# Expert steps of a decoder layer: 64 steps of one expert and 8 of two half blocks, with rows transposed by the loading DMA

### Which function is being tuned?

```
topv, topi = top_k(logits, 4);  w = softmax(topv)          # 4096 tokens, 16 experts
hidden  = gelu(einsum('bld,efd->blef', x, w1) + b1)        # 128 -> 512, per expert
exp_out = einsum('blef,edf->bled', hidden, w2) + b2        # 512 -> 128
fused   = sum_k w[k] * exp_out[topi[k]]
x = layernorm(x + fused)
```

### What does the change do?

The plan counts blocks of 128 rows. It fills 64 steps (`PAIRS`) with full pairs of blocks of one expert; the blocks that are left, at most 16 (`SINGLES`), go two by two into 8 mixed steps, whose halves have an expert each. There are 72 steps (`STEPS`) instead of 80. The plan takes 32 operations instead of 17. A step's rows are loaded by three DMAs instead of one: two that transpose a float16 half of 256 rows on the way into SBUF, and one for the two words of weight and destination. `turn` and `turned` are gone, and `down` follows `up` by two steps instead of three.

```diff
-STEPS = -(-(TOPK * TOKENS + E * (STEP - 1)) // STEP)
+PAIRS = TOPK * TOKENS // STEP
+SINGLES = E
+PLANNED = PAIRS + SINGLES
+STEPS = PAIRS + SINGLES // HALVES
...
-        xg = [take(HALVES, ROW_W) for _ in range(ROWS_RING)]
-        xgT = [take(STEP).bitcast(F16).rearrange("p (a b) -> p a b", a=2) for _ in range(2)]
+        xgT = [take(STEP).bitcast(F16).rearrange("p (a b) -> p a b", a=2) for _ in range(ROWS_RING)]
+        row_wd = [take(HALVES, ROW_W - D) for _ in range(ROWS_RING)]
...
+            def load_step(b, at):
+                for hl in range(2):
+                    halves = rows_dram[bass.ds(at, STEP), hl * D // 2:(hl + 1) * D // 2].bitcast(F16)
+                    sp.dma_start(xgT[b][:, hl, :], halves, transpose=True).then_inc(sem(f"xg_loaded{b}"), 16)
+                sp.dma_start(row_wd[b], rows_dram[bass.ds(at, STEP), W_COL:ROW_W].rearrange("(i p) w -> p i w", p=P)
+                             ).then_inc(sem(f"xg_loaded{b}"), 16)
...
-                    sp.dma_start(xg[b], rows_dram[bass.ds(at[b], STEP), :].rearrange("(i p) w -> p i w", p=P)
+                    load_step(b, at[b])
...
+            def load_singles(b0):
+                at = read_plan(step_row, PAIRS + HALVES * b0, ROWS_RING, SPE, E * REGION)
+                for n in range(ROWS_RING):
+                    b, i = b0 + n // HALVES, n % HALVES
...
+                    for hl in range(2):
+                        half = rows_dram[bass.ds(at[n], P), hl * D // 2:(hl + 1) * D // 2].bitcast(F16)
+                        sp.dma_start(xgT[b][:, hl, i * P:(i + 1) * P], half, transpose=True
+                                     ).then_inc(sem(f"xg_loaded{b}"), 16)
+                    sp.dma_start(row_wd[b][:, i, :], rows_dram[bass.ds(at[n], P), W_COL:ROW_W]
                                  ).then_inc(sem(f"xg_loaded{b}"), 16)
...
-            def turned(j, p):
-                dve.wait_ge(sem("rows_turned"), j + 1)
-                wait(dve, "up", 2 * (j - 1))
-                v.tensor_copy(xgT[p], turn_ps[p]).then_inc(sem("xgT"), 1)
...
             def step(j, b):
-                turned(j, b % 2)
+                if not isinstance(j, int) or 1 <= j <= STEPS:
+                    hid_first(j - 1, (b - 1) % ROWS_RING)
                 if not isinstance(j, int) or j >= 2:
-                    hid_first(j - 2, (b - 2) % ROWS_RING)
-                if not isinstance(j, int) or j >= 3:
-                    scaled(j - 3, (b - 3) % ROWS_RING)
-                if not isinstance(j, int) or j >= 2:
-                    hid_second(j - 2, (b - 2) % ROWS_RING)
+                    scaled(j - 2, (b - 2) % ROWS_RING)
+                if not isinstance(j, int) or 1 <= j <= STEPS:
+                    hid_second(j - 1, (b - 1) % ROWS_RING)
...
-            def turn(j, p, b):
-
-                pe.wait_ge(sem(f"xg_loaded{b}"), 16 // ROWS_RING * (j - b) + 16)
-                wait(pe, "xgT", j - 1)
-                for hl in range(2):
-                    for i in range(HALVES):
-                        ins = nc.tensor.transpose(turn_ps[p][:, hl, i * P:(i + 1) * P],
-                                                  xg[b][:, i, hl * D // 2:(hl + 1) * D // 2].bitcast(F16),
-                                                  ident16[:, :])
-                ins.then_inc(sem("rows_turned"), 1)
-
-            def up(j, p, ex):
-                wait(pe, "xgT", j + 1)
+            def up(j, b, ex):
+                p = b % 2
+                pe.wait_ge(sem(f"xg_loaded{b}"), 48 // ROWS_RING * (j - b) + 48)
...
-                    ins = three(ps, wh, wl, xgT[p][:, 0, :], xgT[p][:, 1, :])
+                    ins = three(ps, wh, wl, xgT[b][:, 0, :], xgT[b][:, 1, :])
...
+            def up_mixed(j, b, ex):
...
+                    for n in range(HALVES):
+                        at = (f % 2) * STEP + n * P
+                        half = slice(n * P, (n + 1) * P)
+                        wh = w1_hi[:, bass.ds(ex[n], 1), f, :].rearrange("p e m -> p (e m)")
+                        wl = w1_lo[:, bass.ds(ex[n], 1), f, :].rearrange("p e m -> p (e m)")
+                        ins = three(banks[2 + 2 * p + f // 2][:, at:at + P], wh, wl,
+                                    xgT[b][:, 0, half], xgT[b][:, 1, half])
...
-            BACK = 3
+            BACK = 2
...
                 for b in range(ROWS_RING):
-                    turn(ROWS_RING * i + b, b % 2, b)
-                    if not peeled or b >= 1:
-                        up(ROWS_RING * i + b - 1, (b - 1) % 2, ex[back + b - 1])
+                    up(ROWS_RING * i + b, b, ex[back + b])
                     if not peeled or b >= BACK:
                         down(ROWS_RING * i + b - BACK, (b - BACK) % ROWS_RING, ex[back + b - BACK])
```

More of the change, by code:

```diff
@@ L54 @@
 HALVES = STEP // P
-STEPS = -(-(TOPK * TOKENS + E * (STEP - 1)) // STEP)
+PAIRS = TOPK * TOKENS // STEP
+SINGLES = E
+PLANNED = PAIRS + SINGLES
+STEPS = PAIRS + SINGLES // HALVES
 ROWS_RING, Y_RING, HID_RING = 8, 4, 4
 PART_BUFS = 4
-STEPS += -STEPS % ROWS_RING
 REGION = TOKENS + STEP
-MULTIPLES = TOKENS // STEP
+MULTIPLES = TOKENS // P
 ROW_W = 130
@@ L68 @@
 N_SCALED = 8
-PADS_PLANNED, N_PLAN = 3, 17
+PADS_PLANNED, N_PLAN = 3, 32
 WORD = 4
-WORDS = STEPS // WORD
+WORDS = PLANNED // WORD
 def decoder_layer(nc, x, xT, ctxT, in_wT, conv_w, conv_b, norm_w, out_wT, dt_bias, a_log, d_param,
@@ L119, in decoder_layer @@
         multiples = sb("multiples", [1, MULTIPLES])
-        step_no = sb("step_no", [1, STEPS])
+        step_no = sb("step_no", [1, PLANNED])
         nibble = sb("nibble", [1, WORDS, WORD])
@@ L214, in decoder_layer @@
         before_e = take(E, E)[0:1, :, :]
-        done = take(STEPS, E)[0:1, :, :]
+        done = take(PLANNED, E)[0:1, :, :]
+        n_blocks = take(E)[0:1, :]
+        n_pairs = take(E)[0:1, :]
+        pairs_upto = take(E + 1)[0:1, :]
+        n_taken = take(E + 1)[0:1, :]
+        n_singles = take(E)[0:1, :]
+        last_single = take(E)[0:1, :]
+        per_pair = take(E)[0:1, :]
+        per_single = take(E)[0:1, :]
+        row_base = take(PLANNED)[0:1, :]
         used["at"] = 0
@@ L270, in decoder_layer @@
         cnt = sb("cnt", [1, E])
[L271 to L276, removed]
+        step_ef = sb("step_ef", [1, PLANNED])
+        row_f = sb("row_f", [1, PLANNED])
+        step_row = sb("step_row", [1, PLANNED], I32)
         step_words = sb("step_words", [1, WORDS], I32)
@@ L281, in decoder_layer @@
         banks = [bank(f"bank{n}") for n in range(8)]
-        turn_ps = [banks[p][:, 0:STEP].bitcast(F16).rearrange("p (a b) -> p a b", a=2) for p in range(2)]
         front, segs, mids = banks[0:2], banks[2:4], banks[4:6]
@@ L439, in load_rows @@
                         sp.wait_ge(sem(f"parts_sent{q}"), 16 * HALVES * n)
-                    sp.dma_start(xg[b], rows_dram[bass.ds(at[b], STEP), :].rearrange("(i p) w -> p i w", p=P)
+                    load_step(b, at[b])
+            load_rows(0)
+            with sp.Fori(1, PAIRS // ROWS_RING) as i:
+                load_rows(ROWS_RING * i)
+            def load_singles(b0):
+                at = read_plan(step_row, PAIRS + HALVES * b0, ROWS_RING, SPE, E * REGION)
+                for n in range(ROWS_RING):
+                    b, i = b0 + n // HALVES, n % HALVES
+                    if i == 0:
+                        sp.wait_ge(sem(f"parts_sent{b % Y_RING}"), 16 * HALVES * ((PAIRS - ROWS_RING + b) // Y_RING + 1))
+                    for hl in range(2):
[3 more added lines that the diff above has]
+                    sp.dma_start(row_wd[b][:, i, :], rows_dram[bass.ds(at[n], P), W_COL:ROW_W]
                                  ).then_inc(sem(f"xg_loaded{b}"), 16)
-            load_rows(0)
-            with sp.Fori(1, STEPS // ROWS_RING) as i:
-                load_rows(ROWS_RING * i)
+            for b0 in range(0, ROWS_RING, ROWS_RING // HALVES):
+                load_singles(b0)
             parts_v = parts_dram.rearrange("(g p n) d -> g p (n d)", p=P, n=GT * TOPK)
@@ L492, in _ @@
                       allow_small_or_imprecise_dtypes=True).then_inc(c, 1)
-            pool.iota(multiples[:, :], [[STEP, MULTIPLES]], base=0, channel_multiplier=0,
+            pool.iota(multiples[:, :], [[P, MULTIPLES]], base=0, channel_multiplier=0,
                       allow_small_or_imprecise_dtypes=True).then_inc(c, 1)
-            pool.iota(step_no[:, :], [[1, STEPS]], base=0, channel_multiplier=0,
+            pool.iota(step_no[:, :], [[1, PLANNED]], base=0, channel_multiplier=0,
                       allow_small_or_imprecise_dtypes=True).then_inc(c, 1)
@@ L588, in send_parts @@
                 for i in range(HALVES):
-                    dst = xg[b][:, i, DST_COL:DST_COL + 1].bitcast(U32)
+                    dst = row_wd[b][:, i, 1:2].bitcast(U32)
                     pool.indirect_dma_start(parts_dram, bass.IndirectOffsetOnAxis(ap=dst, axis=0),
@@ L760, in gelus, with gelus_mixed @@
                                        ).then_inc(sem("hid_high"), 1)
+            def gelus_mixed(j, b, ex):
```

(116 more changed lines are left out.)

### What did one profiled run look like?

The page is one execution under the profiler, slowest core; times in us unless marked ns, Lnnn a source line. Parts: engine busy times, 40 slices in busy tenths (PEclk is TensorE's granted clock), DMA queues, the critical chain, the costliest instruction groups (busy, mean ns, idle before and its releaser), DMA issues. The chain is left out here.

```text
span 672.1 us, 17394 instructions
## 1 busy us (share of the span) xinstructions
PE 560.5 (83%) x5131; PEld 480.0 (71%) x5132; DVE 458.6 (68%) x1217; ACT 357.0 (53%) x802; POOL 390.0 (58%) x430
## 2 busy tenths in 40 slices
PE   3999999999999999954206999999999999996642
PEld 3878888787778787843105898898898898896210
DVE  1854677777878787863724787787787787775465
ACT  0445565655656564632205666676676666763023
POOL 5233145868686868667770665565565657657122
PEclk9999999999999999975557999999999999999676
DMA  7012122323232313122392322232222323331872
GB/s 262 17 56 58 49 73 76 101 80 100 78 102 72 110 58 94 45 90 83 94 144 70 84 68 81 73 81 75 75 79 79 86 66 82 91 117 66 316 235 75
DMA packets 60598, 62.84 MB, mean 93 GB/s; under 512 B 14026, under 2 KB 47442, under 8 KB 59409
## 3 DMA queue, kind: packets, MB, share of 16 engines
q1 hardware_dynamic: 43586, 39.67, 20.9%
q0 software_dynamic: 9280, 17.08, 8.2%
q10 hardware_dynamic: 7696, 5.66, 3.2%
HBM read 38.99 MB, written 25.46 MB: 96 GB/s over the span
## 5 line engine op out<-in xcount | busy, mean ns | idle before, releaser
L590 POOL DMA_INDIRECT parts_dram<-arena x160 | 159.5, 997 | 110.2 <-issue 60.5
L753 ACT ACTIVATE arena<-bank,b_s 128x256 f32<-128x256 f32 x320 | 132.4, 466 | 73.2 <-DVE arena L1145 61.4
L571 POOL DMA_INDIRECT rows_dram<-rows,pos x128 | 130.0, 1016 | 60.4 <-issue 35.4
L1477 PE MATMUL bank<-w,arena 128*128 x640 | 123.0, 220 | 1.8 <-DVE arena L1145 1.8
L1478 PE MATMUL bank<-w,arena 128*128 x640 | 122.3, 220 | 0.0
L1479 PE MATMUL bank<-w,arena 128*128 x640 | 121.8, 219 | 0.0
L1231 PE MATMUL bank<-arena,w_hi 128*128 128x256 f16 x320 | 87.7, 274 | 0.9 <-ACT arena L753 0.3
L1232 PE MATMUL bank<-arena,w_lo 128*128 128x256 f16 x320 | 87.6, 274 | 0.0
L1233 PE MATMUL bank<-arena,w_hi 128*128 128x256 f16 x320 | 87.6, 274 | 0.0
L1154 DVE TENSOR_TENSOR arena<-bank,arena 128x256 f32<-128x256 f32 x80 | 33.9, 424 | 61.1 <-PE bank L1479 61.1
L1477 PEld LDWEIGHTS bank<-w,arena 128*128 128x128 f16 x640 | 62.5, 98 | 7.0 <-issue 4.4
(11 more groups left out here) (225 smaller groups left out, 1331.1 us busy)
## 6 DMA issues: line engine op xcount, KB each, us to landing
arena<-rows_dram SPq DMA_DIRECT2D x80, 130.0 KB, 2.2
arena<-parts_dram SPq DMA_DIRECT2D x8, 1024.0 KB, 7.3
w_stage<-in_w1T_dram SPq DMA_DIRECT2D x16, 256.0 KB, 3.9
w_stage<-in_w2T_dram SPq DMA_DIRECT2D x16, 256.0 KB, 3.1
parts_dram<-arena POOLq DMA_INDIRECT x160
arena<-in_xT_dram SPq DMA_DIRECT2D x4, 512.0 KB, 6.8
xT_g<-in_xT_dram SPq DMA_DIRECT2D x8, 256.0 KB, 3.7
arena<-in_x_dram SPq DMA_DIRECT2D x8, 256.0 KB, 3.1
```

The source lines that it names most:

```text
L571: pool.indirect_dma_start(rows_dram, bass.IndirectOffsetOnAxis(ap=pos[p][:, n:n + 1], axis=0), rows[p][:, t, k, :], None).then_inc(sem(f"r ...
L590: pool.indirect_dma_start(parts_dram, bass.IndirectOffsetOnAxis(ap=dst, axis=0), y_s[b % Y_RING][:, i, :], None, bounds_check=limit, oob_i ...
L753: act.activation(hid[p][:, f, :], hb[:, (f % 2) * STEP:(f % 2 + 1) * STEP], ACT.Gelu, bias=b1_s[:, bass.ds(ex, 1), f:f + 1].rearrange("p e ...
L1477: mm(ps, h[:, f, 1, rows_of_i], w2[:, 0, :], start=(f == 0), stop=False)
```

### How long did it take before?

| | |
|---|---|
| median of 3 runs | 672.57 us (669.96 to 673.99) |
| the profiled execution: time / span of the profile | 674.03 us / 672.1 us |
| TensorE: matmuls / weight loads busy | 560.5 us (83%) / 480.0 us (71%) |
| VectorE, ScalarE, GpSimd busy | 458.6 us, 357.0 us, 390.0 us |
| first transposition of the expert steps starts | 357.7 us |
| last sums of the layer | up to the end of the span |

### Faster or slower?

The kernel now needs 3.7% more time.

The changed kernel takes 695.03 us (median of 4 runs, 693.97 to 697.87) against 671.27 us for the kernel before: ratio 1.0369, 95% interval 1.0329 to 1.0409. The forecast was 634 us.

A forecast was written before the change was run, and what follows sets the result against it. TensorE was taken to bound the expert steps: 190 us for 64 steps plus some 25 for eight mixed ones, 215 instead of 255, 40 less; with the first load perhaps 2 us later, 634 us, range 624 to 725.

The forecast's parts named there:

- TensorE is the limit, and the transposes off it are worth 1.8 us per iteration: Expert steps: TensorE busy 97 of 100 us; without transposes an eight-step iteration falls from 25.5 to 23.7 us, 64 steps to 190.
- The load hides behind 2.8 us of TensorE: Mixed and single-expert steps' loads: at 32 ns per run, 1.5 us of sixteen DMA engines per step plus 0.3 for stores, hidden.
- The adverse case that was named: Expert-step loads: transposed runs cost about 100 ns, a step about 4 us, 72 steps 290 us, end 705 us; slower overall 0.36.
- The forecast's sentence: Transposing loads: 1309 ns per 128x128 block by DMA; four in series an estimated 5.2 us per step, not yet shown by runs.
- Eight mixed steps cost about 25 us: Mixed steps: 24 products of 128 columns replace 12 of 256, 1.34 us; about 2.8 us per step, some 25 with seams.
- The longer plan costs nothing, and the first load may land 2 us later: Before the expert steps: the plan ends before the last rows are scattered; the first load, now three transfers, may land 2 us later.

### Why was the prediction wrong?

The forecast was 634 us, 40 less than before; the change took 695.0, 24 more.

The main cause: the pace of the expert steps went from TensorE to SyncE, the engine that issues the loads. Each transposing DMA takes SyncE 1.2 us to issue, and a step issues two of them and a plain one: 3.3 us per step with the loop's overhead, 26.8 us per eight steps, against 25.5 us that the kernel before took. The 64 steps of one expert took 220 us and the eight mixed ones about 55, together 275 where the 80 steps before took about 255, and TensorE's first work on the expert steps began 4.5 us later (362.2 against 357.7): that sum of 24.5 us accounts for the 23.8 us lost. With one transposing DMA for both halves in place of two, all else as in the change, the kernel took 648.4 us instead of 695.0.

- "TensorE is the limit, and the transposes off it are worth 1.8 us per iteration": right for as long as loads keep up. With one transposing DMA an iteration took 23.8 us, and 23.7 was forecast; the 64 steps took 547.60 - 358.00 = 189.6 us, and 190 was forecast.
- "The load hides behind 2.8 us of TensorE": this is the step that failed. It priced the load by DMA engines alone, at 32 ns per packet, and left out what SyncE, which issues them, pays per DMA: 3.2 us for a step's three. The engines turned out cheaper than thought, 15.6 ns per packet. The adverse case that was named had a step of 4 us, because a transposed run would take 100 ns in the engines, and ended at 705 us. That this lies near the measured 695.0 is luck: the packets were not slow. Halving the rows of each transposing DMA left the kernel at 693.5 us and an issue at 1.2 us, so the cost belongs to the instruction and not to what it moves, over the sizes tried (128 or 256 rows, 128 or 256 columns).
- The Trainium skill (VectorE: DVE Perf Modes, "The three transpose paths") gives 1309 ns for a 128x128 block of bf16 by DMA. The forecast's sentence multiplied it by four blocks. The traces don't agree with that use of it: one DMA of four such blocks took SyncE the same 1.2 us to issue as one of a single block, and a step with two such DMAs took 3.3 us, not the estimated 5.2.
- "Eight mixed steps cost about 25 us": this step failed too, hidden behind the first. In the changed kernel they took 6.9 us each, with SyncE issuing six DMAs for each. With one transposing DMA per block they still took TensorE 5.0 us each, about 40 us for eight. Plain loads and transposes on TensorE, with the new plan, gave 663.7 us and 5.1 us per mixed step, so the transposing loads are not the reason. A mixed step has two experts, thus twice the addresses of weights for TensorE to work out, in between matmuls of half the length. With one expert for both halves, and as many matmuls and weight loads, it fell to 4.0 us, where SyncE's four DMAs became the limit, and with fewer DMAs as well to 3.0 us. That last kernel, which leaves out part of the work, took 629.6 us: with both costs out of the way the forecast sum of 634 us is about met.
- So of the 65 us from 695.0 to 629.6, some 47 are the second transposing DMA (about 31 in the 64 steps of one expert, 15 in the mixed steps), 10.6 the address work and 8.3 SyncE's issue in mixed steps, each the difference of two kernels' medians. The kernel before moved by up to 4 us between these groups of runs, so the last two are the same size as far as is shown. And the last comes only once the address work is gone: with both experts, the shortened issue gave 647.2 us instead of 648.4.
- "The longer plan costs nothing, and the first load may land 2 us later": right as far as is shown. The first load began between 353.6 and 357.4 us in the seven profiles with the longer plan, and between 355.4 and 357.2 in the three with the shorter. In the changed kernel the first product began 4.8 us after its first load began; before, the first transposition began 2.3 us after.

What stays open: the cost of the plain eight-byte load was not taken apart from the rest; the address instructions of the mixed steps were not seen themselves, only what changed when about half of them went; and no kernel had another engine issue part of the loads.

### What carries over to other kernels?

Price a DMA three times: its bytes and packets in the engines, its landing, and its issue on the engine that starts it; where a load is split, the count of DMAs per step times the issue cost is a bound of its own. Fill a transposing DMA as far as the access pattern allows: one DMA for both halves brought 648.4 us where two had 695.0. And when a step is split between two operands chosen at run time, count the address instructions per matmul: the matmuls of 256 columns hid them here, those of 128 did not.

### What did the runs show of the hardware?

A transposing DMA took SyncE mostly 1.17 to 1.23 us to issue, whether it moved 128 or 256 rows of one or two groups of 128 float16 columns, and a plain one mostly 0.44. A packet of the load queue with two transposed halves cost 15.6 ns of a DMA engine on average (256-byte runs and eight-byte ones together), less than the 32 ns of the plain 520-byte rows. A stream of 128-column matmuls at full clock ran 0.056 us apart when addresses stood ready, 0.17 us for three, and 0.23 us for three where each three had two new addresses to work out.
